# Attention values held still while probabilities move, with values placed by DMA and a re-cut expert stage

### What does this kernel compute?

```python
H, DK = 16, 8
scores = (einsum('bhqd,bhkd->bhqk', q, k) * tau + delta) / sqrt(DK)
a = softmax(scores, axis=-1)
v = ctx @ Wv.T + bv
x = x + einsum('bhqk,bhkd->bhqd', a, v).merged() @ Wo.T + bo
...
for e in range(8):                     # expert feed-forward of layer 1
    y = gelu(t @ w1[e] + b1[e]) @ w2[e] + b2[e]
    out = where(route == e, y, out)
x = x + out * route_prob_max
```

### Which lines change?

The value product turns round: VP stands, with the values of 8 heads in 64 columns and a mask of ones, repeated 8 times for each head, in the other 64, and P moves with 512 columns. Row 64+i of the sum is then the denominator that belongs to row i. ScalarE takes 1/denominator as exp(-ln), and VectorE multiplies straight into the transposed layout that the output projection reads, half by half. Values are projected once per layer (two matmuls), get their bias, and 24 small DMAs per layer, on the queue of SyncE, put them into the block layout. In the expert stage, ScalarE applies bias and GELU in four pieces, straight from PSUM, VectorE copies the weights, and the bias b2 times the route probability is added to the stream beforehand. The order of all steps is a new table.

```diff
-VC = DK + 1
-VW = 128
+VW = 2 * HALF * DK
+LAG = [2] * 7 + [1] * 7 + [0] * (NS - 14)
+NWC = 3
+HEADS = [...]          # 12 pieces: (head, tile, row in tile, key, rows)
...
+            def place_values(l):
+                sp.wait_ge(v_ready, l + 1)
+                sp.wait_ge(zeroed, 6 + l)
+                for b in range(B):
+                    for h, j, r, k, n in HEADS:
+                        o = VP[r:r + n, l, b, j, :, h * DK:(h + 1) * DK]
+                        v = VS[k:k + n, l, b].rearrange("p (s d) -> p s d", s=2)[:, :, h * DK:(h + 1) * DK]
+                        sp.dma_start(o, v).then_inc(v_placed[l], 16)
             sp.dma_start(ROWS[:, :], rows.partition_broadcast(128)).then_inc(in_rows, 16)
+            place_values(0)
+            sp.dma_start(ATT[1][:, :], att1).then_inc(in_att[1], 16)
             sp.dma_start(W0[:, :], ffn0w).then_inc(in_w0, 16)
             for i in range(3):
                 sp.dma_start(LB[32 * i:32 * i + 32, :], loraB).then_inc(in_lb, 16)
-            sp.dma_start(ATT[1][:, :], att1).then_inc(in_att[1], 16)
+            place_values(1)
...
+                elif kind == "rd":                       # ScalarE
+                    act.wait_ge(probs_used, NT * (2 * n + half + 1))
+                    act.activation(rden[:, half], acc[half][HALF * DK:, :], ACT.Ln).then_inc(act_chain, 1)
...
+                    act.activation(rden[:, half], rden[:, half], ACT.Exp, scale=-1.0).then_inc(rden_ready, 1)
...
                 elif kind == "vp":                       # VectorE
-                    dve.tensor_tensor(o, v, m, ALU.mult).then_inc(v_ready, 1)
+                    dve.tensor_tensor(VS[:, l], bank(s)[0:KEYS, 0:B * D].rearrange("p (b d) -> p b d", b=B), bv,
+                                      ALU.add).then_inc(v_ready, 1)
                 elif kind == "on":                       # VectorE
+                    dve.tensor_tensor(OT[64 * half:64 * half + 64, b], acc[half][0:HALF * DK, :], rden[:, half],
+                                      ALU.mult).then_inc(on_ready, 1)
...
                 elif kind == "pv":                       # TensorE
-                    for qt in range(NQ):
-                        c = (qt % 2) * 2 * cols + half * cols
-                        ins = pe.matmul(acc[qt // 2][:, c:c + VW], P[0:w, n % NP, 128 * qt:128 * qt + 128],
-                                        VP[0:w, l, b, j, half],
...
+                    pe.matmul(acc[half][:, :], VP[0:w, l, b, j, half], P[0:w, n % NP, :], start=(j == 0),
+                              stop=(j == NT - 1)).then_inc(probs_used, 1)
-                elif kind == "ot":
...
                 elif kind == "moe":                      # ScalarE
-                        act.activation(W1C[:, n % 2], W1[:, bass.ds(expert * F, F)], ACT.Identity).then_inc(w1_ready, 1)
-                        act.activation(HG1[:, t % NHB], HB[:, t % 2], ACT.Gelu_apprx_tanh).then_inc(gelu_ready, 1)
+                        for k in range(NF):
+                            c = slice(128 * k, 128 * (k + 1))
+                            ins = act.activation(HG1[:, t % NHB, c], hidden[t % 2][:, c], ACT.Gelu_apprx_tanh,
+                                                 bias=B1[:, bass.ds(expert[t] * NF + k, 1)])
...
                 elif kind == "moe":                      # VectorE
+                        dve.tensor_copy(W1C[:, n % NWC], W1[:, bass.ds(expert[n] * F, F)]).then_inc(w1_ready, 1)
-                        dve.tensor_tensor(HB[:, t % 2].rearrange("p (k n) -> p k n", k=NF),
...
+                        dve.scalar_tensor_tensor(XS[:, n, 0:D], B2[:, bass.ds(expert[n] * D, D)], XS[:, n, R_P:R_P + 1],
+                                                 XS[:, n, 0:D], ALU.mult, ALU.add).then_inc(based, 1)
-                        link(dve.tensor_tensor(YB[:, n % 2], acc[n % 2][:, 0:D], B2[:, bass.ds(expert[n] * D, D)], ALU.add))
...
```

More of the change, by code:

```diff
@@ L65 @@
 WARM = 13
-FILL = 3
-FILL_N = 160
 NHB = 3
-SPARE = HALF * (DK + 1) * 3 + VW
+LAG = [2] * 7 + [1] * 7 + [0] * (NS - 14)
+NWC = 3
+HEADS = [(h, j, max(h * KEYS, STARTS[j]) - STARTS[j], max(h * KEYS, STARTS[j]) - h * KEYS,
+          min((h + 1) * KEYS, STARTS[j] + WIDTHS[j]) - max(h * KEYS, STARTS[j]))
+         for h in range(HALF) for j in range(NT)
+         if max(h * KEYS, STARTS[j]) < min((h + 1) * KEYS, STARTS[j] + WIDTHS[j])]
 RS8 = 1.0 / float(np.sqrt(np.float32(DK)))
@@ L76 @@
 A_BQ = A_O + D
-A_BV = A_BQ + G
-A_N = A_BV + 1
+A_N = A_BQ + G
 C_ID = 0
@@ L94 @@
 R_BO0, R_WOB, R_BO1, R_GB, R_SB = 0, D, 2 * D, 3 * D, 3 * D + E
-R_N = R_SB + E
+R_BV = R_SB + E
+R_N = R_BV + 2 * D
 W_GA, W_WI, W_WO = 0, E + E * R, E + E * R + F
@@ L111, in schedule @@
     table = """
[L112 to L126, removed]
@@ L127, in schedule @@
-        pv/1/1/0 max/1/1/15 ot/1/0 mt/1/1/1 wo/1/0 pv/1/1/1 ln/3/0 sc/1/1/4:6 pv/1/1/2:4 sc/1/1/6 xn/3/0 pv/1/1/4
-        xt/3/0 pv/1/1/5 route/0 sc/1/1/7 pv/1/1/6 prob/0 sc/1/1/8 rank/0 pv/1/1/7 sc/1/1/9 pv/1/1/8:10 on/1/1 tiles/0
-        ot/1/1 wo/1/1 ln/3/1 xn/3/1 moe/-1 xt/3/1 moe/0 route/1 moe/1 prob/1 rank/1 tiles/1
+        ln/0/0 xn/0/0 kp/0 xt/0/0 vp/0 ks/0 q/0/0/0:2 km/0/0 max/0/0/0:2 one/0 max/0/0/2:8 ln/0/1 mt/0/0/0 max/0/0/8
+        pre/0/0 max/0/0/9:13 sc/0/0/0 max/0/0/13 sc/0/0/1 max/0/0/14 xn/0/1 max/0/0/15 pv/0/0/0 xt/0/1 sc/0/0/2:4
@@ new lines, in schedule @@
+        q/0/1/0 mt/0/0/1 q/0/1/1 pv/0/0/1 sc/0/0/4 max/0/1/0 pv/0/0/2 vp/1 max/0/1/1 sc/0/0/5:7 pv/0/0/3 max/0/1/2
+        pv/0/0/4 sc/0/0/7 rd/0/0/0 max/0/1/3:5 km/0/1 max/0/1/5 sc/0/0/8 pv/0/0/5:7 max/0/1/6:8 pv/0/0/7 sc/0/0/9
+        on/0/0/0 pv/0/0/8 mt/0/1/0 pv/0/0/9 max/0/1/8 rd/0/0/1 max/0/1/9 one/1 max/0/1/10 on/0/0/1 sc/0/1/0 max/0/1/11
+        sc/0/1/1 max/0/1/12:14 sc/0/1/2 wo/0/0 sc/0/1/3 ln/1/0 max/0/1/14:16 pv/0/1/0 sc/0/1/4 pv/0/1/1:3 xn/1/0
+        pv/0/1/3 xt/1/0 pv/0/1/4 mt/0/1/1 gate/0 sc/0/1/5 kp/1 ut/0 sc/0/1/6 pv/0/1/5 pre/1/0 hid/0/0:4 rd/0/1/0
@@ new lines, in schedule @@
+        sc/0/1/7 out/0 sc/0/1/8 ln/2/0 sc/0/1/9 pv/0/1/6:8 xn/2/0 on/0/1/0 ks/1 pv/0/1/8 km/1/0 xt/2/0 q/1/0/0
+        pv/0/1/9 max/1/0/0 pre/0/1 max/1/0/1:8 rd/0/1/1 on/0/1/1 q/1/0/1 mt/1/0/0 wo/0/1 sc/1/0/0 ln/1/1 max/1/0/8
+        xn/1/1 max/1/0/9:11 pv/1/0/0 sc/1/0/1:3 max/1/0/11 xt/1/1 max/1/0/12:14 sc/1/0/3 gate/1 max/1/0/14 pv/1/0/1
+        max/1/0/15 sc/1/0/4 pv/1/0/2 pre/2/0 ut/1 mt/1/0/1 hid/1/0:2 km/1/1 hid/1/2 pre/1/1 hid/1/3 out/1 sc/1/0/5:7
+        pv/1/0/3 ln/2/1 pv/1/0/4 rd/1/0/0 xn/2/1 sc/1/0/7 on/1/0/0 xt/2/1 pv/1/0/5 q/1/1/0:2 max/1/1/0 pv/1/0/6
@@ new lines, in schedule @@
+        max/1/1/1:3 sc/1/0/8:10 max/1/1/3:6 pv/1/0/7 max/1/1/6:9 pv/1/0/8 mt/1/1/0 pv/1/0/9 max/1/1/9:11 sc/1/1/0
+        max/1/1/11 rd/1/0/1 max/1/1/12:14 on/1/0/1 max/1/1/14 sc/1/1/1:3 max/1/1/15 pv/1/1/0 sc/1/1/3 wo/1/0 pre/2/1
+        ln/3/0 pv/1/1/1 mt/1/1/1 pv/1/1/2 sc/1/1/4 pv/1/1/3 xn/3/0 sc/1/1/5:7 pv/1/1/4 rd/1/1/0 pv/1/1/5 xt/3/0
+        on/1/1/0 sc/1/1/7:9 route/0 sc/1/1/9 pv/1/1/6:8 prob/0 rank/0 pv/1/1/8:10 rd/1/1/1 tiles/0 on/1/1/1 wo/1/1
+        ln/3/1 xn/3/1 xt/3/1 moe/-1 route/1 moe/0 rank/1 tiles/1 moe/1 prob/1
@@ L166, in banks @@
             keys = [(*s, 0), (*s, 1)]
-        elif kind in ("max", "q", "xt", "vp", "mt", "ot", "wo", "gate", "ut", "hid", "out", "route", "rank"):
+        elif kind in ("max", "q", "xt", "vp", "mt", "wo", "gate", "ut", "hid", "out", "route", "rank"):
             keys = [s]
@@ L174, in banks, with build @@
     return uses
[L177 to L189, removed]
+def build(nc, x, ctx, att0, att1, consts, small, rows, ffn0w, loraB, sw, w1, b1, w2, b2, empty, out):
     steps = schedule()
@@ L192, in build @@
     nth = order(steps)
-    free_acc = spare_acc(steps)
     before = {}
@@ L206, in build @@
         X = sb("X", [128, B, NQ, D])
-        CTX = sb("CTX", [128, B, 3 * KEYS])
+        CTX = sb("CTX", [128, B, KEYS])
         ATT = [sb(f"ATT{l}", [128, A_N]) for l in range(2)]
@@ L236, in build @@
         KG = sb("KG", [KR, B, G, GP], F32R)
+        VS = sb("VS", [KEYS, 2, B, D])
         VP = sb("VP", [TW, 2, B, NT, 2, VW])
@@ L241, in build @@
         P = sb("P", [TW, NP, S])
-        rden = sb("rden", [128, B, NQ, H])
-        ON = sb("ON", [128, B, NQ, D])
+        rden = sb("rden", [HALF * DK, 2, S])
         OT = sb("OT", [128, B, S])
@@ L272, in build @@
         spare = HT[:, :, :, :].rearrange("p b k n -> p (b k) n")
-        W1C, HB, HG1 = spare[:, 0:2], spare[:, 2:4], spare[:, 4:4 + NHB]
+        W1C, HG1 = spare[:, 0:NWC], spare[:, NWC:NWC + NHB]
         token = sb("token", [128, NS], I32)
@@ L316, in build @@
         v_ready = sem("v_ready")
+        v_placed = [sem(f"v_placed{l}") for l in range(2)]
         qh_ready = sem("qh_ready")
@@ L325, in build @@
         on_ready = sem("on_ready")
-        ot_ready = sem("ot_ready")
+        rden_ready = sem("rden_ready")
         x_ready = sem("x_ready")
@@ L347, in build @@
         hidden_full = sem("hidden_full")
-        biased = sem("biased")
         gelu_ready = sem("gelu_ready")
```

(162 more changed lines are left out.)

1 line of the change is left out of this document (removed).

### What does the profiler show before the change?

The page is one execution under the profiler, slowest core; times in us unless marked ns, Lnnn a source line. Parts: engine busy times, 40 slices in busy tenths (PEclk is TensorE's granted clock), DMA queues, the critical chain, the costliest instruction groups (busy, mean ns, idle before and its releaser), DMA issues.

```text
span 202.1 us, 3632 instructions
## 1 busy us (share of the span) xinstructions
PE 171.4 (85%) x1141; PEld 145.1 (72%) x1141; DVE 131.0 (65%) x386; ACT 92.5 (46%) x172; POOL 59.3 (29%) x73
## 2 busy tenths in 40 slices
PE   7837899989999969588999999873499999999950
PEld 2516778979949946474895779862499999999950
DVE  3599967598743776984264985455347676676750
ACT  5490466344551343322238254262233777678610
POOL 8873030001305150020011002025202774544551
PEclk9985999999999997999999999999755999999996
DMA  6999990000000000000000000002710273000000
GB/s 188 296 358 407 486 362 5 0 3 0 2 0 3 0 0 0 0 5 0 0 0 0 3 0 0 0 5 105 222 69 3 107 206 116 24 9 6 20 25 2
DMA packets 9218, 15.36 MB, mean 76 GB/s; under 512 B 1578, under 2 KB 6069, under 8 KB 9136
## 3 DMA queue, kind: packets, MB, share of 16 engines
q1 hardware_dynamic: 7680, 13.00, 18.6%
q0 software_dynamic: 1088, 1.60, 2.4%
q10 hardware_dynamic: 432, 0.53, 0.9%
HBM read 13.53 MB, written 5.44 MB: 94 GB/s over the span
## 4 chain that ended last, share of the span: by engine, by line
PE 64%; DVE 23%; issue 5%; ACT 4%; POOL 2%; DVEq 0%; ACTq 0%; POOLq 0%
PE scores L1091 12%; PE acc L990 11%; PE acc L1102 9%; DVE QG L716 4%; PE shared L946 4%; PE shared L1047 4%; PE shared L928 3%; PE scores L971 3%; PE acc L880 3%; PE shared L1033 3%; PE shared L900 2%; DVE MR L726 2%; PE shared L921 2%; DVE stats L657 2%; PE shared L1020 2%
## 5 line engine op out<-in xcount | busy, mean ns | idle before, releaser
L990 PE MATMUL acc<-VP,P 123*128 123x128 f32 (+1 forms) x320 | 41.8, 276 | 0.7 <-ACT P L595 0.6
L990 PEld LDWEIGHTS acc<-VP,P 123*128 123x128 f32 (+1 forms) x320 | 39.8, 191 | 2.8 <-ACT P L595 1.0
L595 ACT ACTIVATE P<-scores 123x512 f32<-123x512 f32 (+1 forms) x40 | 22.9, 595 | 26.6 <-PE scores L971 23.8
L726 DVE TENSOR_REDUCE MR<-shared 128x4 f32<-128x308 f32 x64 | 26.9, 470 | 2.2 <-PE shared L946 2.0
L1091 PE MATMUL scores<-XST,HT 128*128 128x128 f32 x176 | 26.9, 303 | 0.3 <-ACT XST L630 0.3
L504 POOL TENSOR_TENSOR X<-X,ROWS 128x512 f32<-128x512 f32 x6 | 7.6, 1272 | 65.7 <-DVE XN L675 65.7
L946 PE MATMUL shared<-KG,QG 98*128 98x308 f32 x64 | 21.2, 392 | 6.6 <-issue 3.2
L518 POOL DMA_INDIRECT out<-XS,token x22 | 21.4, 971 | 16.2 <-DVE XS L861 14.0
L1091 PEld LDWEIGHTS scores<-XST,HT 128*128 128x128 f32 x176 | 24.7, 217 | 0.9 <-ACT XST L630 0.8
L851 DVE TENSOR_TENSOR HT<-scores,B 128x512 f32<-128x512 f32 x22 | 15.2, 692 | 14.0 <-PE scores L1091 12.9
L1102 PE MATMUL acc<-W,HT 128*128 x176 | 24.0, 282 | 0.2 <-DVE XS L861 0.2
(11 more groups left out here) (122 smaller groups left out, 251.9 us busy)
## 6 DMA issues: line engine op xcount, KB each, us to landing
W<-in_w SPq DMA_DIRECT2D x16, 256.0 KB, 7.6
slots<-in_empty SPq DMA_DIRECT2D x1, 2860.0 KB, 16.9
XS<-slots SPq DMA_DIRECT2D x2, 650.0 KB, 5.7
XS<-slots SPq DMA_DIRECT2D x2, 390.0 KB, 4.1
W<-in_ffn0w SPq DMA_DIRECT2D x1, 534.0 KB, 8.0
XS<-slots SPq DMA_DIRECT2D x2, 260.0 KB, 2.7
X<-in_x SPq DMA_DIRECT2D x2, 256.0 KB, 4.5
B<-in_b SPq DMA_DIRECT2D x1, 512.0 KB, 6.5
```

The costliest lines, as they stand in the source:

```text
L595: act.activation(P[0:w, n % NP], scores[n % 2][0:w, :], ACT.Exp).then_inc(probs_ready, 1)
L726: dve.tensor_reduce(MR[:, b, qt, g, 2:2 + HG], bank(s)[:, 0:GK].rearrange("p (h k) -> p h k", h=HG), AX.X, ALU.max).then_inc(max_read, 1)
L990: ins = pe.matmul(acc[qt // 2][:, c:c + VW], P[0:w, n % NP, 128 * qt:128 * qt + 128], VP[0:w, l, b, j, half], start=(t == 0 and qt % 2 == ...
```

### How long did it take before?

| what | value |
| --- | --- |
| time, median of 3 runs | 204.04 us |
| the profiled execution: its time / its span | 203.96 us / 202.1 us |
| TensorE busy | 171.4 us (85%) |
| VectorE busy | 131.0 us (65%) |
| ScalarE busy | 92.5 us (46%) |
| chain that ended last | TensorE 64%, VectorE 23%, issue 5%, ScalarE 4% |
| exponential of one tile, 123x512 (L595), mean | 595 ns |
| transposes of the divided result (L1000) | 16, 2.5 us busy |
| sums on 128x512 from PSUM by VectorE (L753), mean | 688 ns |
| division of the values, 8 reciprocals (L739) and 8 products (L744) | 2.3 us and 3.0 us busy |

### What was expected?

TensorE was taken as nearly full from 25 to 135 us, VectorE at about 10 to 25 us, TensorE alone from 160 us. Terms summed to 9 us at most; two thirds, 6 us, gave 198.0 us, range 193.5 to 203.5 us.

### What happened to the run time?

The kernel now needs 1.1% more time.

The changed kernel takes 205.45 us (median of 10 runs, 204.91 to 206.78) against 203.43 us before (median of 10, 202.16 to 204.07): ratio 1.0106, 95% interval 1.0075 to 1.0138. It is slower by about 2 us; 198.0 us was forecast, with a range to 203.5 us. The profiled execution took 207.13 us, with a span of 204.3 us (before: 203.96 and 202.1 us).

The account below looks back on a forecast made before the run.

Parts of the forecast that it names:

- strongest rival: Layer 0's 24 serial placing DMAs land well after the first value product is due; engines stall, 208 us; slower: 0.14.
- thinner projections: Value projections shrink from 40 instructions to 8, about 7 us less TensorE time, some 4 us of it where TensorE sets pace.
- fewer instructions: In the value product, fewer and longer instructions were allowed 1 us, with most of its 41.8 us staying.
- dropped transposes: The transposes, 2.5 us busy, vanish, which was priced at 1.5 us.
- 1.5 us on VectorE at the start: The 20 masked copies of 5.6 us leave VectorE, half of them where it is full: about 1.5 us gained.
- its other two terms: The end of the last attention, priced at a 1 us gain, and the expert stage's lighter tail, at 0.3 us.
- logarithm, exponential and product: End of the last attention, before the projection: 1.9 us or less instead of 3.0 us, a gain of 1 us.
- The steady pace: In the expert stage, TensorE's two products per tile stay, so its pace was to stay unchanged.

### Why was the prediction wrong?

**The main cause.** The change was forecast at 198.0 us and took 205.45 us, because the 24 small DMAs that place the values of layer 0 pass one queue in series, at 0.83 us each. They are issued from 9.3 to 29.3 us, so the first value product starts at 30.5 us instead of 23.9 us, and TensorE stands idle for 6.1 us before it. With 2 placements in layer 0 instead of 24 (most values left out) the kernel took 199.1 us; with 12 DMAs per layer that each serve both batches, all computed, it took 198.96 us. The wait is 6.5 us of the time (205.45 - 198.96), more than all that the change gains. The Trainium skill, "DMA: Bandwidth & Descriptors", section "Issuing engines are not separate DMA queues", calls the sequencer's time to initiate a DMA usually small relative to the DMA itself. Here it is not: a turn of 0.83 us stands beside 2.0 us from issue to landing, and in the row the turns make up 20.0 of the 21.1 us from the first issue to the last landing, nearly whatever the bytes (0.87 us a turn with twice as many). Its section "Rules for kernel authors" says to coalesce many small transfers into a larger one. The runs agree, with the 6.5 us above.

**The step that failed.** In the prediction's sum, the wait of the first value product for the placements stands at nothing; it measured 6.1 us of idle TensorE. The prediction named just this wait as its strongest rival, with 208 us, but did not price the row, and so gave slower only 14 in 100. The price could be bounded from the trace before, where loads on the same queue took turns of 0.42 to 0.80 us (three in 2.39 us in the first line, one of 0.43 us in the second):

```profile
3.73 2.39 SPq L415 DMA_DIRECT2D LB<-in_loraB  x3
...
11.40 0.43 SPq L421 DMA_DIRECT2D W<-in_w  x1
```

So 24 turns from about 10 us on end at 20 to 29 us, and the shortest landing on that queue was 2.1 us. That already reaches the time at which the product was due. The prediction also put that time at about 30 us, from a chain of waits that shows a later value product; the timeline before has the first one at 23.88 us. Both errors hid the collision. The rival came as described, the lower clock included (granted 0.50 from 20 to 30 us); its price was 2.0 us and not 4 us, since the rest of the change still gained.

**What the gains came to.** For the attention, the prediction counted about 6.5 us on TensorE for thinner projections, fewer instructions and dropped transposes, and 1.5 us on VectorE at the start (with its other two terms 9.3 us, which it called 9 at most). The start gained nothing: without the late placement the first value product comes at 24.2 us instead of 23.9 us, although VectorE lost its copies. From the kernel before to the one with 12 DMAs per layer, in the stretch between the first projections of the two layers, TensorE's busy time fell by 4.6 us (69.7 to 65.1 us) and the stretch by 2.3 us (77.0 to 74.7 us); the other half became idle time of TensorE. So work taken from a nearly full engine gave back about half there. What held the stretch instead is not shown: with about 5 us of dummy work for TensorE, on top of the 12 DMAs, the kernel took 199.35 us, but TensorE was busy only 3.1 us longer (163.0 to 166.2 us), as its mean granted clock was 0.932 instead of 0.909.

**The end of the attention.** At the end of the last attention, logarithm, exponential and product instead of division, transposition and bias were priced at 1.9 us against 3.0 us, and measured 2.2 us. The mechanism was right, but the 0.8 us fell on batch 1 while the chain that ended last ran through the routing of batch 0, so they were no gain there.

**The expert stage gained more than forecast.** It was given 0.3 us. The steady pace stayed at 1.9 us per tile, as forecast, but the start of the stage became shorter. The new stage alone, put into the kernel before, took 201.72 us against 203.29 us. In its trace TensorE stands at half its clock for the first 8.0 us of the stage instead of 11.8 us, which is worth 1.9 us, and idles 0.5 us less; why its clock rose earlier was not isolated. In the changed kernel the stage is 4.7 us shorter, of which 1.7 us are products that the new order puts ahead of it.

**The sum.** Without the late placement the change gains 4.3 us (203.29 to 198.96 us), about 1.6 us of it from the expert stage; the late placement takes 6.5 us. That leaves a loss of 2.2 us, beside the 2.0 us measured. So the forecast of 198.0 us would nearly have held without the wait, but in part by luck: the start, priced at 1.5 us, gave nothing, and the expert stage gave over 1 us more than its 0.3 us.

### What carries over to other kernels?

Before small copies are moved from a compute engine to DMA, count the DMAs, multiply by the turn that one takes on its queue in the trace at hand, and set the end beside the start of the first reader in the timeline, not beside a later reader in the chain. If it collides, make fewer and larger DMAs: laying the destination out so that one DMA serves both batches halved the row here and turned a loss of 1% into a gain of 2%. And work that is removed from a busy engine is not worth its busy time: here about half came back between the projections, and nothing at the start.

### What did the hardware show that was not expected?

- A turn of a placing DMA on SyncE's queue cost 0.64 to 1.10 us, with 0.9 to 4.8 KB in runs of 32 bytes, whereas loads of 256 KB on the same queue mostly took 0.43 us. The smallest pieces were not the cheapest (0.9 KB: 0.88 us, 3.9 KB: 0.64 to 0.71 us). Doubled to 1.9 to 9.6 KB, the placing turn cost 0.87 us on the mean.
- More work for TensorE was in part paid by its clock. With 48 dummy instructions (an estimate of 5 us at 107 ns each) it was busy 3.1 us longer, at a mean granted clock of 0.932 instead of 0.909, and the run took 199.35 us instead of 198.96 us.
- The expert stage starts at half of TensorE's clock, for 11.8 us in the kernel before, 8.0 us with the new stage alone and 6.0 us after the change, although TensorE is busy nearly throughout. Ahead of it TensorE did little (0.94 us of work from 140 to 145 us before, 2.46 us from 140 to 150 us after).
